# Expert tiles of a mixture layer: the gate and up product from high and low halves

**Profiler page.** How to read it: one execution, slowest core, us unless ns; L and a number is a source line. 1 busy time by engine, 2 the same in 40 slices (tenths; PEclk the granted TensorE clock), 3 DMA queues, 4 the chain that set the end, 5 groups by cost and what they waited for, 6 DMA issues and landing times. The chain is left out here.

```text
span 1365.3 us, 19998 instructions
## 1 busy us (share of the span) xinstructions
PE 1241.1 (91%) x7018; PEld 888.8 (65%) x7019; DVE 829.8 (61%) x1636; ACT 637.6 (47%) x1177; POOL 307.8 (23%) x328
## 2 busy tenths in 40 slices
PE   5889999999899788389999899989999999999997
PEld 4545555555354467266666687867878787787886
DVE  5577777677686487612222466477677846846644
ACT  2245556556566454123333346455364554645433
POOL 3313223233222132122221112023012311301100
PEclk9989999999899799589999999999999999999999
DMA  6241311411453133664444755145444313222231
GB/s 233 72 133 35 111 45 45 115 31 51 131 147 105 53 141 138 252 223 153 154 142 136 248 195 185 47 148 183 152 144 143 129 60 124 98 72 93 85 131 39
DMA packets 89842, 168.00 MB, mean 123 GB/s; under 512 B 10704, under 2 KB 51184, under 8 KB 87184
## 3 DMA queue, kind: packets, MB, share of 16 engines
q1 hardware_dynamic: 83424, 145.99, 31.8%
q0 software_dynamic: 6320, 20.71, 5.3%
HBM read 118.18 MB, written 48.23 MB: 122 GB/s over the span
## 5 line engine op out<-in xcount | busy, mean ns | idle before, releaser
L453 DVE TENSOR_REDUCE row_max<-ps_banks 128x1 f32<-128x512 f32 (+3 forms) x352 | 214.7, 638 | 73.5 <-PE ps_banks L613 71.6
L326 ACT ACTIVATE weightsT<-ps_banks 128x512 f32<-128x512 f32 (+1 forms) x352 | 182.9, 562 | 122.7 <-PE ps_banks L631 121.2
L612 PE MATMUL ps_banks<-k_stack,q_stack 96*128 96x256 bf16 (+3 forms) x512 | 141.0, 309 | 4.7 <-DMA k_stack<-k_stack 3.8
L631 PE MATMUL ps_banks<-q_stack,k_stack 98*128 98x256 bf16 (+3 forms) x512 | 130.0, 306 | 12.0 <-DMA q_stack<-maxT 7.8
L255 POOL TENSOR_SCALAR_AFFINE_SELECT weightsT<-weightsT 128x512 f32<-128x512 f32 x128 | 81.0, 645 | 235.0 <-ACT weightsT L326 235.0
L79 PE MATMUL ps_gate<-xc,gate_up_h 128*128 128x512 f32 x240 | 96.8, 404 | 13.5 <-DVE gate_up_l L1587 7.4
L1546 ACT CAST act_h<-act 128x512 fp32r<-128x512 f32 x60 | 37.1, 619 | 147.6 <-DVE act L1703 147.5
L1222 PE MATMUL slot_ps_g<-experts,slot_xT 128*128 x376 | 97.0, 402 | 7.5 <-ACT slot_xT L1083 1.3
L613 PE MATMUL ps_banks<-causal,ident 128*128 128x128 bf16 x512 | 101.8, 224 | 0.0
L641 PE MATMUL ps_banks<-weightsT,v_pad 128*32 128x512 f32 (+3 forms) x1024 | 97.2, 452 | 2.2 <-POOL weightsT L255 2.2
L79 PE MATMUL ps_up<-xc,gate_up_h 128*128 128x512 f32 x240 | 95.9, 400 | 0.8 <-DVE act L1703 0.8
(11 more groups left out here) (247 smaller groups left out, 2640.1 us busy)
## 6 DMA issues: line engine op xcount, KB each, us to landing
slot_y<-slot_y SPq DMA_DIRECT2D x47, 256.0 KB, 2.8
raw_g<-folded_g SPq DMA_DIRECT2D x17, 512.0 KB, 3.3
xc<-xnT SPq DMA_DIRECT2D x8, 1024.0 KB, 8.3
wo_raw<-folded_g SPq DMA_DIRECT2D x16, 512.0 KB, 3.3
experts<-in_experts SPq DMA_DIRECT2D x10, 756.0 KB, 4.4
q_parts<-qkT_parts SPq DMA_DIRECT2D x48, 128.0 KB
q_stack<-q_parts SPq DMA_DIRECT2D x32, 192.0 KB
experts<-in_experts SPq DMA_DIRECT2D x2, 2364.0 KB, 10.5
```

Source lines behind the costliest of these rows:

```text
L326: nc.scalar.activation(weights(n, j)[:, hs[0]:hs[-1] + 1, 0:w], scoreT_bank(n, r)[:, 0:len(hs) * w].rearrange("p (h n) -> p h n", n=w), AC ...
L453: nc.vector.tensor_reduce(row_max[n % 2][:, at:at + (len(hs) - 1) * TPB + 1:TPB], score_bank(n, k)[:, 0:len(hs) * w].rearrange("p (h n) -> ...
L612: nc.tensor.matmul(out[:, o * w:(o + 1) * w], qs[n % BUF][0:KS, h, i * P:(i + 1) * P], ks[n % BUF][0:KS, 0:w], start=True, stop=False)
L631: last = nc.tensor.matmul(scoreT_bank(n, r)[:, o * w:(o + 1) * w], ks[n % BUF][0:KM, j * P:(j + 1) * P], qs[n % BUF][0:KM, h, j * P:T], st ...
```

**Old kernel.**

- time before, median of 3 runs: 1374.27 us (1372.97 to 1377.07)
- the profiled execution: its own time: 1367.05 us
- its span in the trace: 1365.3 us
- busy over the span: PE 1241.1 us (91%), DVE 829.8 (61%), ACT 637.6 (47%), POOL 307.8 (23%)
- gate and up products of the tiles on TensorE, first to last start: 580.7 to 752.4 us
- 640 to 670 us: busy, of 30 us: PE 28.84, DVE 8.82, ACT 9.98; granted clock 1.00
- 580 to 610 us: busy, of 30 us: PE 24.65, DVE 4.66, ACT 7.01; granted clock 0.80
- result copy on VectorE, 128x512 float32 out of PSUM (L1185): 692 ns mean

**Task.**

```python
gu_s = x2 @ shared_w_gate_up.T                    # shared expert
g_s, u_s = jnp.split(gu_s, 2, axis=-1)
shared_out = jax.nn.silu(g_s) * u_s @ shared_w_down.T
probs = jax.nn.softmax(x2 @ gate_w.T, axis=-1)    # 16 experts, top 2
...
gu = jnp.einsum('th,eih->eti', x2, w_gate_up)     # 512 -> 2 x 128 for each expert
g, u = jnp.split(gu, 2, axis=-1)
act = jax.nn.silu(g) * u
out_e = jnp.einsum('eti,ehi->eth', act, w_down)   # 128 -> 512
moe_out = jnp.einsum('eth,te->th', out_e, combine)
```

**Patch.** The gate and up product of each tile is made of three float32r products of high and low halves (`split_product`, which other phases use) in place of one float32 product. ScalarE copies the expert's gate and up weights of a tile (128 x 1024) to a rounded high half, VectorE subtracts to get the low half; both read the tile's offset into a register of their own, and run two tiles ahead, into two buffers that lie in memory of `acc` that is free in this phase. The turned rows get a high half from ScalarE's copy, and VectorE subtracts for the low half, ahead of `product` of the tile before. Turn and down products stay float32, and TensorE still reads the offset for the down product. (The three new semaphores are left out.)

```diff
@@ -1003,7 +1003,10 @@
         sb = lambda n, shape, dt=F32: ctx.enter_context(nc.sbuf_tensor(n, shape, dt))
         ps = lambda n, shape, dt=F32: ctx.enter_context(nc.psum_tensor(n, shape, dt))
         rows = [sb(f"slot_rows{i}", [P, D]) for i in range(3)]
-        xT = [sb(f"slot_xT{i}", [P, KD, P]) for i in range(2)]
+        xT = [sb(f"slot_xT{i}", [P, KD, P], F32R) for i in range(2)]
+        xl = [nc.alloc_sbuf_tensor_at(f"slot_xl{i}", [P, KD, P], F32R, offset=m.wo_raw_at + (KD - 1 + i) * D * 4) for i in range(2)]
+        NG = KD * 2 * INTER
+        halves = [nc.alloc_sbuf_tensor_at(f"slot_weights{i}", [P, 2, NG], F32R, offset=m.acc_at + c * TPB * D * 4) for i, c in enumerate((0, 3))]
         silu, act, actT = ([sb(f"slot_{n}{i}", [P, INTER]) for i in range(2)] for n in ("silu", "act", "actT"))
         y = [sb(f"slot_y{i}", [P, D]) for i in range(2)]
         expert, number = sb("expert_number", [P, NE]), sb("tile_number", [P, TILES])
@@ -1082,6 +1085,12 @@
                     a.wait_ge(s.slot_gu, i - 1)
                 nc.scalar.copy(xT[i % 2][:], ps_x[:, i % 2]).then_inc(s.slot_xT, 1)
 
+            def weight_high(i):
+                w = a.value_load(weight_at[0:1, i:i + 1], min_val=0, max_val=(NE - 1) * NW)
+                if i >= 2:
+                    a.wait_ge(s.slot_gu, i - 1)
+                nc.scalar.copy(halves[i % 2][:, 0], m.experts[:, bass.ds(w, NG)]).then_inc(s.slot_wh, 1)
+
             def gate(i):
                 a.wait_ge(s.slot_gu, i + 1)
                 if i >= 2:
@@ -1094,12 +1103,18 @@
                     a.wait_ge(s.slot_down, i - 1)
                 nc.scalar.copy(actT[i % 2][:], ps_a[:, i % 2, 0:P]).then_inc(s.slot_actT, 1)
 
+            a.wait_ge(s.weight_at, 1)
+            a.wait_ge(s.experts_in, 16 * (LOADS + 2))
+            weight_high(0)
             turned(0)
+            weight_high(1)
             for i in range(TILES):
                 gate(i)
                 if i + 1 < TILES:
                     turned(i + 1)
                 act_turned(i)
+                if i + 2 < TILES:
+                    weight_high(i + 2)
 
         @block.vector
         def _(v):
@@ -1184,10 +1199,27 @@
                     v.wait_ge(s.y_out[i % 2], 16 * (i // 2))
                 nc.vector.tensor_copy(y[i % 2][:], ps_y[:, i % 2, :]).then_inc(s.slot_y, 1)
 
+            def weight_low(i):
+                w = v.value_load(weight_at[0:1, i:i + 1], min_val=0, max_val=(NE - 1) * NW)
+                v.wait_ge(s.slot_wh, i + 1)
+                nc.vector.tensor_tensor(halves[i % 2][:, 1], m.experts[:, bass.ds(w, NG)], halves[i % 2][:, 0], ALU.subtract).then_inc(s.slot_wl, 1)
+
+            def turned_low(i):
+                v.wait_ge(s.slot_xT, i + 1)
+                nc.vector.tensor_tensor(xl[i % 2][:], ps_x[:, i % 2], xT[i % 2][:], ALU.subtract).then_inc(s.slot_xl, 1)
+
+            v.wait_ge(s.weight_at, 1)
+            weight_low(0)
+            turned_low(0)
+            weight_low(1)
             for i in range(TILES):
+                if i + 1 < TILES:
+                    turned_low(i + 1)
                 product(i)
                 if i:
                     result(i - 1)
+                if i + 2 < TILES:
+                    weight_low(i + 2)
             result(TILES - 1)
             v.wait_ge(s.top_weight, 3)
 
@@ -1209,18 +1241,19 @@
             def turn(i):
                 pe.wait_ge(s.rows_in[i % 3], 16 * (i // 3) + 16)
                 if i >= 2:
-                    pe.wait_ge(s.slot_xT, i - 1)
+                    pe.wait_ge(s.slot_xl, i - 1)
                 for k in range(KD):
                     last = nc.tensor.transpose(ps_x[:, i % 2, k, :], rows[i % 3][:, k * P:(k + 1) * P], m.ident[:])
                 last.then_inc(s.slot_turned, 1)
 
-            def gate_up(i, w):
-                pe.wait_ge(s.slot_xT, i + 1)
+            def gate_up(i):
+                pe.wait_ge(s.slot_xl, i + 1)
+                pe.wait_ge(s.slot_wl, i + 1)
                 if i >= 2:
                     pe.wait_ge(s.slot_act, i - 1)
                 for k in range(KD):
-                    last = nc.tensor.matmul(ps_g[:, i % 2, 0:2 * INTER], xT[i % 2][:, k, :], m.experts[:, bass.ds(w + k * 2 * INTER, 2 * INTER)],
-                                            start=k == 0, stop=k == KD - 1)
+                    high, low = (halves[i % 2][:, h, k * 2 * INTER:(k + 1) * 2 * INTER] for h in range(2))
+                    last = split_product(nc, ps_g[:, i % 2, 0:2 * INTER], xT[i % 2][:, k, :], xl[i % 2][:, k, :], high, low, k == 0, k == KD - 1)
                 last.then_inc(s.slot_gu, 1)
 
             def turn_act(i):
@@ -1241,7 +1274,7 @@
             here = address(0)
             pe.wait_ge(s.experts_in, 16 * (LOADS + 2))
             for i in range(TILES):
-                gate_up(i, here)
+                gate_up(i)
                 if i + 1 < TILES:
                     turn(i + 1)
                 if i:
@@ -1908,14 +1942,16 @@
 class Memory:
 
 
-    def __init__(self, sb, at):
+    def __init__(self, sb, at, base):
         self.experts = at("experts", [P, NE * NW], F32, EXPERTS_AT)
         self.xc = at("xc", [P, 2, 2, KD, T], F32R, XC_AT)
         self.x = sb("x", [P, NT, D])
+        self.acc_at = base()
         self.acc = sb("acc", [P, NT, D])
         self.top_at, self.top_gap = sb("top_at", [P, NT, 2]), sb("top_gap", [P, NT])
         self.pair_at, self.pair_weight = sb("pair_at", [P, NT * 2], U32), sb("pair_weight", [P, 2, NT])
 
+        self.wo_raw_at = base()
         self.wo_raw, self.router_raw = sb("wo_raw", [P, KD, D]), sb("router_raw", [P, KD, P])
         self.wo_h = at("wo_h", [P, KD, D], F32R, WO_H_AT)
         self.first_g, self.first_d = self.wo_raw[:, 0:2, :].rearrange("p k n -> p (k n)"), self.wo_raw[:, 2, :]
@@ -1954,7 +1990,7 @@
         sem = lambda n: ctx.enter_context(nc.semaphore(n))
         sb = lambda n, shape, dt=F32: ctx.enter_context(nc.sbuf_tensor(n, shape, dt))
         at = lambda n, shape, dt, offset: nc.alloc_sbuf_tensor_at(n, shape, dt, offset=offset)
-        s, m, dram = Semaphores(sem), Memory(sb, at), Dram(nc, ins, out)
+        s, m, dram = Semaphores(sem), Memory(sb, at, lambda: nc.sbuf_base), Dram(nc, ins, out)
         done = []
         with ExitStack() as first:
             first_sem = lambda n: first.enter_context(nc.semaphore(n))
```

More of the change, by code:

```diff
@@ L1890, in last_phases @@
         self.slot_aT, self.slot_actT, self.slot_down, self.slot_y = (sem(n) for n in "slot_aT slot_actT slot_down slot_y".split())
+        self.slot_wh, self.slot_wl, self.slot_xl = (sem(n) for n in "slot_wh slot_wl slot_xl".split())
         self.product_in, self.mask_in = (sem(n) for n in "product_in mask_in".split())
```

**Outcome.** New time over old: 1.0276, so slower.

| | before | after |
|---|---|---|
| median of 4 runs each | 1373.62 us | 1409.71 us (1407.88 to 1410.37) |
| profiled span | 1365.3 us | 1408.4 us |
| granted clock over the span | 0.963 | 0.962 |
| one tile to the next, in the steady stretch | 3.53 us | 4.42 us |
| first to last turn of an activation | 585.2 to 753.4 us | 589.4 to 793.8 us |

The changed kernel is slower: 1.0276 times the time before, with a 95% interval of 1.0237 to 1.0314, that is 36 us. The forecast was 1420 us within 1402 to 1450. The profiled executions are 43 us apart, as that of before was a quick one. From the first to the last turn of an activation they take 168.3 and 204.4 us, 36.1 us apart. Of the rest, 2.7 us had come up before the sorting was done (its last step starts at 576.4 and 579.1 us), 1.5 stand between it and the first turn, and 2.7 behind the last turn.

A forecast was written before the change was run, and what follows sets the result against it. TensorE at full clock was taken to set the pace, its tiles lengthening to about 4.55 us. 44 tiles times 1.03 is 45, plus 1 for the first tile, on 1374.3 gave 1420 us, 8 times in 10 between 1402 and 1450.

The forecast's parts named there:

- the gate and up product gets shorter, 1.6 us instead of 1.99: On TensorE, twelve 256-column products of the split form, one starting every 0.12 us, span about 1.6 us instead of 1.99.
- the product waits behind the token subtraction: VectorE subtracts for the tokens' low half (0.69 us) before multiplying silu by up, ending 2.1 us after gate and up.
- 0.83 us pass again between the turn and the next gate and up: On TensorE, the address is still read for the down product, so gate and up starts 0.83 us behind the turn's load.
- The period: Time from one tile to the next on TensorE: about 4.55 us, 1.03 more than before.
- the first tile waits for its split, under 1 us: At the start, the first tile also waits for its weights to be split, under 1 us, counted as 1.
- the two rings just fit: TensorE's loop and a second through product, turn, activation copy, address read, high and low copies both take about 4.5 us.
- the second ring: Loop of subtraction, product, turn, activation copy, address read up to 0.8 us, high copy, low copy: about 4.5 us.
- 44 tiles pay and the first few wait for the store: Some 44 of 47 tiles pay 1.03 us each; the first few wait for result stores behind large loads, as before.
- The forecast of 46: Total added time: 44 tiles times 1.03 is 45 us, plus 1 for the first tile.
- the strongest way to end not slower: VectorE's subtraction hidden behind turn and down work, no address read before the product: 0.4 us less a tile, 1357 us.
- The clock: Risk on TensorE: a lower granted clock in the new gaps would cost gate and up alone 1.4 us more a tile.

**Why the forecast of 1420 us was near, and what it had wrong.**

**The cause.** The changed kernel took 1409.7 us where the kernel before took 1373.6, because VectorE subtracts for the low half of the next tile's tokens (0.69 us) before it multiplies silu by up, and this subtraction waits for ScalarE's copy of the tokens. The turn of the activation starts 2.04 us behind gate and up and no longer 0.71, and the next gate and up comes behind it. Tiles are 4.42 us apart where they were 3.53. With nothing changed but the product put ahead of the subtraction, they came 3.65 us apart and the kernel took 1379.1 us. So the order costs 0.77 of the 0.89 us a tile, and 31 us of the kernel's time. The other 0.12 go when the weight split is left out of the loop as well (3.51 us a tile).

**That the gate and up product gets shorter, 1.6 us instead of 1.99:** right. Twelve float32r products of 256 columns, 0.116 us apart, took 1.64 us at full clock. The Trainium skill, page "TensorE: Matmul & The Clock Gate", section "Back-to-back issue gap", lists 262 cycles as the gap of an isolated matmul of 256 columns, at 2.4 GHz an estimate of 0.109 us; the trace is 6% above it.

**That the product waits behind the token subtraction:** right in kind and order, its end forecast 2.1 us behind gate and up and measured at 1.99 (665.81 + 0.28 against 664.10). The forecast's own terms, 1.07, 0.69 and 0.29, add up to 2.05. Measured, the subtraction started at 1.10 and the product 0.08 us before the record of the subtraction ended.

**That 0.83 us pass again between the turn and the next gate and up:** 0.12 too much; measured 0.71. In the kernel before, each step of the gate and up product took its operand's address from the register, and the trace has a register operation of 0.042 to 0.051 us in front of each; the new product reads fixed buffers. From TensorE's last semaphore step to the weight load of gate and up pass 0.20 us in the kernel before (644.62 to 644.82), with one such operation between them, and 0.08 in the changed one (666.78 to 666.85), with none. So the 0.12 us lie at that place; that the operation is their cause is argued, as no run took it out alone.

**The period, 4.55 us forecast and 4.42 measured:** this is the mis-sized term of the sum. The forecast's parts add up to 4.58 (turn at 2.15, then 0.83, then 1.6). The turn came 0.11 us earlier and the 0.83 were 0.12 shorter, while gate and up with its first weight load took 1.67. So each tile cost 0.89 us more than before, where the forecast had 1.03.

**That the first tile waits for its split, under 1 us:** right. From the last step of the sorting to the first gate and up product pass 4.3 us in the kernel before and 5.0 in the changed one.

**That the two rings just fit** (TensorE's own chain, and the one of product, turn, activation copy, high and low weight copy)**:** the weight split did lie beside the chain, for leaving it out of the loop left the time at 1411.4 us. The forecast gave the second ring, by way of the weight copies, 4.5 us with an address read of up to 0.8 us on ScalarE; the idle time there was 0.36 us, and the ring measured 4.25 us, seen when TensorE's read of the address was moved ahead of the turn: 1400.9 us and 4.25 us a tile. Only with the split left out and the read moved ahead did the whole 26 us come back (1383.3 us, 3.79 us a tile). The slack of the second ring was 0.17 us a tile.

**That 44 tiles pay and the first few wait for the store "as now":** the count was near, the mechanism wrong. In the kernel before, VectorE waits 6.7 us for a store behind 4 MB of loads, and the start costs 5.9 us, part of it because TensorE's granted clock falls to 0.50 behind the wait. The changed kernel reaches that point later and does not wait at all; its start costs 1.1 us. This gave back about 5 us: 46 steps of 0.89 are 41 us, less 5, 36. The forecast of 46 was thus 10 too high, half of it by this and half by the period. The 36.1 us of the profiled tiles equal the 36.1 between the two medians partly by luck, for in the profiled executions another 7 us stand ahead of the tiles and behind them.

**That the strongest way to end not slower was 1357 us, with the subtraction hidden behind other work and no address read in front of the product:** not reached by any kernel here, and so not tested. With the product first and no weight split in the loop the kernel took 1372.5 us, 0.9991 of the kernel before (0.9966 to 1.0016), but the address read was still there and the subtraction was not hidden. It ended 1.79 us behind gate and up, where turn and address read were through at 1.42. The low half of the tokens is an operand of the next gate and up, and in each order run here it is made between the two, so it eats the 0.35 us by which the product is shorter. An order in which TensorE turns the tokens two tiles ahead was not run.

**The clock:** the risk that the new gaps would lower the granted clock did not come in the steady stretch. TensorE was busy 22.6 of 30 us and kept 1.00. The forecast priced a lower clock at 1.4 us more for gate and up; the runs have that product at the lower level too, at the start of the changed kernel (granted clock 0.53 from 584 to 588 us), where its matmuls came 0.21 us apart in place of 0.116, which is 1.2 us more for twelve.

**What to carry to other kernels.**

When a faster form of a matmul needs its operand split, count the split among what feeds the matmul: here 0.35 us were won on TensorE and 0.69 us of VectorE were put in front of it, and the run with the product first and the weight split left out of the loop came out at no gain. Put the operation that another engine waits for now ahead of the one that prepares a later tile; moving that one line was worth 31 us. Where two rings have nearly one length, shortening either alone shows little (0 and 9 us here, 26 together), so one must try both before either is called free.

**What the runs showed of the hardware.**

**VectorE overlaps the ends of operations.** The product was recorded as starting at 665.81 while the subtraction before it ran until 665.89; with TensorE's address read early, the token subtraction started at 672.12 and the weights' one before it ended at 672.21. The Trainium skill, page "VectorE: DVE Perf Modes", section "The DRAIN you can't avoid", has the next operation start only when the pipe is empty, and a next operation that is not held start earlier. By the records of this trace 0.08 to 0.09 us overlap, and a ring of several such steps is shorter than the sum of its durations: 4.25 us for a sum of 4.35.

**GpSimd's gathers stand still beside VectorE's weight subtraction.** The indirect DMA that fetches a tile's rows takes GpSimd 947 ns on average between 620 and 750 us in the kernel before, 1097 in the changed one, 1118 with the product first, 1756 with the address read early, and 945 to 946 in each of the three kernels without the split in the loop. In the changed kernel it starts at 664.82, 0.31 us ahead of the end of the weight subtraction (665.13), and takes 1.13 us; with the early read it starts at 671.26, 0.95 us ahead of the end (672.21), and takes 1.76. So it ends 0.82 and 0.81 us behind the end of the subtraction, and all 96 gathers of the three kernels with the split in the loop end 0.82 to 0.83 us behind it in that stretch, whenever they started. By these records the gather does not run slower, it stops until the subtraction is through. ScalarE's high copy had ended before either of these two gathers began. The two gathers on the timeline, and then the groups by line of the changed kernel, of the one with the early read, and of the one with the early read and no split:

```profile
664.82 1.13 POOL L1071 DMA_INDIRECT slot_rows<-xn_rows,slot_token  x1 [3.31 <-PE slot_ps_x L1246]
```

```profile
671.26 1.76 POOL L1071 DMA_INDIRECT slot_rows<-xn_rows,slot_token  x1 [2.49 <-PE slot_ps_x L1246]
```

```profile
L1071 POOL DMA_INDIRECT slot_rows<-xn_rows,slot_token x30 | 32.9, 1097 | 100.5 <-PE slot_ps_x L1246 100.5
```

```profile
L1071 POOL DMA_INDIRECT slot_rows<-xn_rows,slot_token x31 | 54.4, 1756 | 77.3 <-PE slot_ps_x L1246 77.3
```

```profile
L1071 POOL DMA_INDIRECT slot_rows<-xn_rows,slot_token x35 | 33.1, 946 | 99.4 <-PE slot_ps_x L1242 99.4
```

The subtraction reads two operands from SBUF. The Trainium skill, page "VectorE: DVE Perf Modes", section "Two Vector instructions with no wait between them", names a second SBUF read interface that VectorE shares with GpSimd, and the trace agrees with it; no run here tells it from another cause. GpSimd still waits 2.5 us or more in each tile for TensorE (77.3 us in 31 times at the least), so it cost nothing.
